# Moving the turn of the gates and spreading the bias products in the experts stage of a metaformer layer

## The chip, the core and the metric

The kernel runs on one core of a Trainium2 chip. The metric is the device time of one execution in microseconds (us); a run's time is that of the slowest core, and here there is only one. Several runs of the kernel are summed up by their median. One execution was taken with the hardware profiler, and all rows below come from that one.

The engines are named as the profile names them: PE is TensorE's matmuls and PEld its weight loads, DVE is VectorE, ACT is ScalarE, POOL is GpSimd, SP is SyncE. PE writes PSUM only; here DVE and ACT read it.

## The reference

One layer of a metaformer on an image of 4 x 64 channels x 128 x 128, in f32: a window attention with convolution and an MLP, and after it a mixture of experts on rows of 128 values. Only the second is touched. For every row of 128 values (a token; 32,768 of them):

```python
t = t + ffn(ln_t(t), router_w, router_b, expert_w, expert_b)

def ffn(x, router_w, router_b, expert_w, expert_b):      # 8 experts, 128 -> 128, the best 2 count
    router_probs = softmax(x @ router_w + router_b)
    top_p, top_i = top_k(router_probs, 2)
    top_p = top_p / sum(top_p)
    expert_out = einsum('bnd,edc->bnec', x, expert_w) + expert_b
    gathered = take_along_axis(expert_out, top_i[..., None], axis=2)
    return einsum('bnk,bnkc->bnc', top_p, gathered)
```

## The kernel before, in words

Five engines run five programs that meet at semaphores. Stage N normalises the input; then for each of 4 images come stages A, attention and C; last comes **the experts stage** (`d_step` in every program). It has 32 steps (`STEPS`) of 8 tiles (`G8`) of 128 tokens. It is pipelined four deep: `stages` hands each program the steps `cur`, `nxt`, `new` and `newest`, that is i, i+1, i+2 and i+3, and it runs 4 steps per turn of a loop (`Fori`, line 80). The order of the work is written out by hand, engine by engine:

- **SP** waits for both bias additions of a step, loads the rows four steps ahead (`d_load`, L481), then waits for the step's last sum and writes it out (`d_store`, L487).
- **DVE** (`d_step`, L1124): for `cur` two bias additions (`bias`, L1132: a PSUM bank plus the input rows into `d_acc`, four tiles each) and eight times `combine(t)` (L1144 to L1158: four multiplications of a tile's expert outputs 4 to 7 by their gates); for `nxt` the gating in four parts between them (`gating`: part 0 from L1079, part 1 from L1089, part 2 from L1101, part 3 from L1111 to L1122, whose last instruction stores the gates); for `newest` the moments (L947, L952).
- **POOL**: four sums `total(h)` of two tiles each (L1312 to L1318), and between the third and the fourth the small normalisation chain for `newest` (`ln_small`, L1189 to L1195).
- **ACT**: `norm(0)` and `norm(1)` apply that chain to `new` (L896, four tiles each), `scale(t)` (L884) multiplies expert outputs 0 to 3 by their gates, L912 stores the turned rows, L916 is the exponential of the gating, and L922 stores the turned gates.
- **PE**: eight times `experts(t)` (L738: a tile of rows by all 8 experts, two PSUM banks; it waits until `combine` and `scale` have freed the banks of tile t-2), the turning of `new`'s rows (L756), its logits (L772), the turning of the gates to 64 x 128 (L764), and two bias products (L747: the turned gates by the expert biases, four tiles each). The turned gates and both bias products use one PSUM bank, `DB`, one after the other: the gates are written when the second bias of the step ahead is added, the first product when ACT has copied the gates out, the second product when the first has been added.

PE's step in program order is: bias product 0, experts 0, bias product 1, experts 1, 2, 3, turning of the rows, experts 4 and 5, turning of `nxt`'s gates, experts 6, logits, experts 7. A tile of experts, a bias product and a turned row show as 4, 2 and 1 records in the trace. The logits of `new` also wait until `nxt`'s gates are stored (`d_g`, L770).

The lines that carry the order on PE and on DVE:

```python
if cur:                                             # PE, L743
    for h in range(2):
        pe.wait_ge(d_gte, cur.i + 2)                # the gates are copied out
        pe.wait_ge(d_bi, 2 * cur.i + h + 1)
        pe.matmul(DB, d_gT, d_eb[...], start=True, stop=True).then_inc(d_bm, 1)
        experts([h])
for t in range(G8):                                 # DVE, L1160
    if cur and t < 2:
        bias(t)
    if cur:
        combine(t)
    if t in (0, 1, 3, 4) and nxt:
        gating(nxt, (0, 1, 3, 4).index(t))
```

Of the kernel before, what the change touches and what calls it, by code (L numbers as in the profile page):

```python
# [11 lines left out]
P = 128  # L12
# [14 lines left out]
E = 8  # L27
# [7 lines left out]
G8 = 8  # L35
# [83 lines left out]
def build(nc, x, w_embed, g1, b1, w_qkv, conv_w0, conv_b0, conv_w1, conv_b1, w_proj, b_proj, g2, b2,  # L119
# [7 lines left out]
    with ExitStack() as ctx:  # L127
# [160 lines left out]
        def settle(eng):  # L288

            eng.sem_inc(s_settled, 1)  # L290
# [223 lines left out]
        def _(pe):  # L514
# [215 lines left out]
            def d_step(steps):  # L730
                cur, nxt, new, newest = steps

                def experts(ts):
                    for t in ts:
                        pe.wait_ge(d_cb, G8 * cur.i + t + 2)
                        pe.wait_ge(d_sc, G8 * cur.i + t + 2)
                        for h in range(2):
                            mm = pe.matmul(DY[t % 2][:, h, :], d_xT[:, cur.k, t, :],  # L738
                                           d_ew[:, 4 * h:4 * h + 4, :].rearrange("p e n -> p (e n)"),
                                           start=True, stop=True)  # L740
                        mm.then_inc(d_y, 1)

                if cur:  # L743
                    for h in range(2):
                        pe.wait_ge(d_gte, cur.i + 2)
                        pe.wait_ge(d_bi, 2 * cur.i + h + 1)
                        pe.matmul(DB, d_gT, d_eb[:, 4 * h:4 * h + 4, :].rearrange("p t n -> p (t n)"),  # L747
                                  start=True, stop=True).then_inc(d_bm, 1)
                        experts([h])
                    experts([2, 3])  # L750
                if new:
                    pe.wait_ge(d_nm, new.i + 3)
                    pe.wait_ge(d_xt, 2 * new.i + 1)
                    for h in range(2):
                        for t in range(4):
                            mm = pe.transpose(DT[h][:, P * t:P * t + P], d_xl[:, 4 * h + t, :], ident[:, :])  # L756
                        mm.then_inc(d_tr, 1)
                if cur:
                    experts([4, 5])
                if nxt:  # L760
                    pe.wait_ge(d_g, nxt.i + 2)
                    pe.wait_ge(d_bi, 2 * nxt.i + 1)
                    settle(pe)
                    pe.transpose(DB[0:E * G8, 0:P], d_gate[:, nxt.k % 2, :, :].rearrange("p t e -> p (t e)"),  # L764
                                 ident[:, :]).then_inc(d_gt, 1)
                if cur:
                    experts([6])
                if new:
                    pe.wait_ge(d_xt, 2 * new.i + 3)
                    pe.wait_ge(d_g, new.i + 1)  # L770
                    for t in range(G8):
                        mm = pe.matmul(DL[:, E * t:E * t + E], d_xT[:, new.k, t, :], d_rw, start=True, stop=True)  # L772
                    mm.then_inc(d_lg, 1)
                if cur:
                    experts([7])
# [5 lines left out]
        def _(act):  # L781
# [93 lines left out]
            def d_step(steps):  # L875
                cur, nxt, new, newest = steps

                def scale(ts):

                    for t in ts:  # L880
                        act.wait_ge(d_y, G8 * cur.i + t + 1)
                        act.wait_ge(d_out, G8 // 2 * cur.i + t // 2 + 2)
                        for e in range(E_ACT):
                            a = act.activation(d_scaled[:, e, t % 4, :],  # L884
                                               DY[t % 2][:, e // 4, P * (e % 4):P * (e % 4) + P],
                                               ACT.Copy, scale=d_gate[:, cur.k % 2, t, e:e + 1])
                        a.then_inc(d_sc, 1)

                def norm(h):

                    q = new.k % 2
                    if h == 0:
                        act.wait_ge(d_rs, new.i + 3)
                        act.wait_ge(d_tr, 2 * new.i + 1)
                    for t in range(4 * h, 4 * h + 4):
                        a = act.activation(d_xl[:, t, :], d_x[:, new.k, t, :], ACT.Identity,  # L896
                                           bias=lnr[:, q, 3, t:t + 1], scale=lnr[:, q, 1, t:t + 1])
                    if h == 1:
                        a.then_inc(d_nm, 1)

                if new:
                    norm(0)
                if cur:
                    scale([0])
                if new:
                    norm(1)
                if cur:
                    scale([1, 2, 3])
                if new:
                    for h in range(2):  # L910
                        act.wait_ge(d_tr, 2 * new.i + h + 2)
                        act.copy(d_xT[:, new.k, 4 * h:4 * h + 4, :].rearrange("p t n -> p (t n)"), DT[h]) \  # L912
                            .then_inc(d_xt, 1)
                if nxt:
                    act.wait_ge(d_df, nxt.i + 1)
                    act.activation(d_s[:, 1, :], d_s[:, 0, :], ACT.Exp).then_inc(d_e2, 1)  # L916
                if cur:
                    scale([4, 5])
                if nxt:
                    act.wait_ge(d_gt, nxt.i + 3)  # L920
                    act.wait_ge(d_bm, 2 * nxt.i + 1)
                    act.copy(d_gT, DB[0:E * G8, 0:P]).then_inc(d_gte, 1)  # L922
                if cur:
                    scale([6, 7])

# [4 lines left out]
        def _(dve):  # L930
# [193 lines left out]
            def d_step(steps):  # L1124
                cur, nxt, new, newest = steps

                def bias(h):

                    q = cur.k % 2
                    dve.wait_ge(d_st[q], DMA * (2 * cur.fill - 1 + cur.k // 2))  # L1130
                    dve.wait_ge(d_bm, 2 * cur.i + h + 2)
                    dve.tensor_tensor(d_acc[:, q, 4 * h:4 * h + 4, :].rearrange("p t n -> p (t n)"), DB,  # L1132
                                      d_x[:, cur.k, 4 * h:4 * h + 4, :].rearrange("p t n -> p (t n)"),
                                      ALU.add).then_inc(d_bi, 1)

                def combine(t):

                    q = cur.k % 2
                    dve.wait_ge(d_bi, 2 * cur.i + t // 4 + 2)
                    dve.wait_ge(d_y, G8 * cur.i + t + 1)  # L1140
                    dve.wait_ge(d_out, G8 // 2 * cur.i + t // 2 + 2)
                    acc, other = d_acc[:, q, t, :], d_scaled[:, E_ACT, t % 4, :]
                    half = (E - E_ACT) // 2
                    for m in range(half):  # L1144
                        before = 2 * (half - 1) * (G8 * cur.i + t) + 2 * (m - 1)
                        for z, s in enumerate((acc, other)):
                            e = E_ACT + 2 * m + z
                            y, g = DY[t % 2][:, e // 4, P * (e % 4):P * (e % 4) + P], d_gate[:, q, t, e:e + 1]
                            if m > 0:
                                dve.wait_ge(d_ac, before + z + 1)  # L1150
                            if m == 0 and z == 1:
                                ins = dve.tensor_scalar(s, y, g, None, ALU.mult)  # L1152
                            else:
                                ins = dve.scalar_tensor_tensor(out=s, in0=y, scalar=g, in1=s,  # L1154
                                                               op0=ALU.mult, op1=ALU.add)
                            if m < half - 1:
                                ins.then_inc(d_ac, 1)
                    ins.then_inc(d_cb, 1)  # L1158

                for t in range(G8):  # L1160
                    if cur and t < 2:
                        bias(t)
                    if cur:
                        combine(t)
                    if t == 0 and nxt:
                        dve.wait_ge(d_lg, nxt.i + 1)
                    if t in (0, 1, 3, 4) and nxt:
                        gating(nxt, (0, 1, 3, 4).index(t))
                    if t == 5 and newest:
                        q = newest.k % 2  # L1170
                        dve.wait_ge(d_ld[newest.k], DMA * newest.fill)
                        dve.wait_ge(d_rs, newest.i + 1)
                        moments([d_x[:, newest.k, i, :] for i in range(G8)], q, d_bn, d_mv, newest.i)
# [180 lines left out]
```

## Time and profile before

| | |
|---|---|
| median of 3 runs | 6278.98 us (6265.89 to 6281.08) |
| the profiled execution | 6276.12 us, of it the span of the core 6274.3 us |
| instructions | 106,957 |
| busy over the span | PE 89%, DVE 69%, ACT 61%, POOL 60% |
| mean granted clock of PE | 0.963 of full speed |

The shares are means over all stages. Times in rows are us from the start of the span. The experts stage is its last eighth: its first gates are turned at 5485.4 us and its last at 6243.7 us, and the span ends at 6274.3 us. In a timeline row the columns are start, duration (us), engine, line, operation, written tile <- read tiles, shape and count of records; the bracket at the end is the idle time of the engine just before and what ended it. Ends on PE are modelled, so the start of the next record on PE is the better end. PEclk is the granted clock: 1.00 is 2.4 GHz, 0.50 is 1.2 GHz, and there is nothing between but means of the two.

### The profile page before, as it was taken

The page shows a single profiled execution, that of the slowest core. Times are in us where ns is not written, and L with a number is a line of the kernel's source. Part 1 is how long each engine was busy: PE and PEld are TensorE (multiplying, and loading weights), DVE is VectorE, ACT ScalarE, POOL GpSimd, SP SyncE. Part 2 cuts the span into 40 slices and gives each one's busy share as a digit, 9 for nine tenths or more (in the row PEclk, how much of TensorE's full clock was granted, in tenths as well). Part 3 has the DMA queues.
Part 4 walks back from the last instruction along what each step waited for, and adds up shares of the span by engine and source line. Part 5 has one row for each costly group of instructions (what it writes and reads, how often), then busy time and mean ns, then how long its engine had stood idle before and what let it go on. Part 6 is the DMA issues. An engine that isn't in the chain of part 4 may idle for free. (4 is left out here: it accounts for less than half of the span.)

```text
span 6274.3 us, 106957 instructions
## 1 busy us (share of the span) xinstructions
PE 5612.9 (89%) x28078; PEld 1977.1 (32%) x28078; DVE 4342.1 (69%) x9217; ACT 3853.0 (61%) x8341; POOL 3750.5 (60%) x6810
## 2 busy tenths in 40 slices
PE   0699999897899999996999998969999989888888
PEld 0322222344222222443222223442222224334443
DVE  4577788554777887445778885547778865477776
ACT  6677777535577777336777774356777763355554
POOL 4677777313777776126777773147777751166666
PEclk9899999999899999998999999989999999899998
DMA  8111111111111111111111111111111111111111
GB/s 224 39 39 39 39 39 39 39 47 37 38 39 39 39 39 31 51 44 36 39 39 39 39 39 40 45 35 41 39 39 39 39 40 43 44 44 41 44 44 31
DMA packets 386492, 278.80 MB, mean 44 GB/s; under 512 B 88721, under 2 KB 352721, under 8 KB 386001
## 3 DMA queue, kind: packets, MB, share of 16 engines
q1 hardware_dynamic: 386000, 273.13, 18.6%
q8 instruction: 201, 3.29, 0.2%
q14 instruction: 291, 2.38, 0.1%
HBM read 86.17 MB, written 50.33 MB: 22 GB/s over the span
## 5 line engine op out<-in xcount | busy, mean ns | idle before, releaser
L984 DVE TENSOR_REDUCE mx<-ps 128x2 f32<-128x1024 f32 x2048 | 2413.4, 1221 | 738.8 <-PE ps L560 730.3
L828 ACT ACTIVATE work<-ps 128x512 f32<-128x512 f32 x4096 | 2227.8, 599 | 721.9 <-PE ps L572 687.7
L572 PE MATMUL ps<-work 98*128 98x512 f16 (+1 forms) x4096 | 1346.9, 385 | 32.4 <-ACT work L828 7.9
L1279 POOL TENSOR_TENSOR cv_acc<-cv_acc,cv_tmp 128x192 f32<-128x192 f32 (+1 forms) x1792 | 1126.5, 629 | 0.0
L582 PE MATMUL ps<-work,vaug 128*20 128x512 f32 x8192 | 1080.5, 599 | 36.5 <-ACT work L828 3.8
L1273 POOL TENSOR_SCALAR cv_tmp<-vT,cw 128x192 f32<-128x192 f32 (+1 forms) x2048 | 893.2, 439 | 319.7 <-POOL cv_acc L1279 319.7
L870 ACT ACTIVATE work<-ps,cols 128x512 f32<-128x512 f32 x512 | 351.8, 687 | 758.8 <-PE ps L678 755.3
L1189 POOL TENSOR_TENSOR lnr<-mv,konst 128x4 f32<-128x4 f32 (+1 forms) x320 | 64.0, 200 | 1135.5 <-DVE mv L952 1107.0
L560 PE MATMUL ps<-work 64*128 64x512 f16 x4096 | 633.3, 388 | 117.1 <-DMA work<-parts 80.2
L572 PEld LDWEIGHTS ps<-work 98*128 98x128 f16 (+1 forms) x4096 | 335.3, 97 | 1183.2 <-ACT work L828 736.1
L738 PE MATMUL ps<-work,att 128*128 128x512 f32 x1024 | 523.1, 653 | 22.9 <-DVE imgT L1154 22.9
L678 PE MATMUL ps<-imgT 128*128 128x512 f32 x1024 | 483.1, 594 | 3.8 <-DVE imgT L1048 3.6
L884 ACT ACTIVATE imgT<-ps,work 128x128 f32<-128x128 f32 x1024 | 291.9, 368 | 313.1 <-PE ps L738 312.9
L1267 POOL TENSOR_SCALAR cv_acc<-vT,cw,cb 128x256 f32<-128x256 f32 x256 | 140.5, 549 | 558.9 <-ACT vT L852 558.9
L947 DVE BATCH_NORM_STATS2 stat<-ps 128x6 f32<-128x128 f32 x1024 | 227.8, 285 | 278.3 <-PE ps L536 145.6
L1191 POOL TENSOR_TENSOR lnr<-lnr,konst 128x4 f32<-128x4 f32 (+1 forms) x320 | 362.8, 1134 | 25.1
L1242 POOL TENSOR_TENSOR parts<-qk_sb,parts 128x512 f16<-128x512 f32 x256 | 296.4, 1158 | 20.5
L592 PE MATMUL ps<-imgT,wqk 128*128 128x512 f32 x512 | 291.6, 653 | 8.0 <-ACTq L295 5.1
L560 PEld LDWEIGHTS ps<-work 64*128 64x128 f16 x4096 | 117.5, 94 | 547.7 <-issue 339.1
L582 PEld LDWEIGHTS ps<-work,vaug 128*20 128x20 f32 x8192 | 147.5, 97 | 439.0 <-ACT work L828 229.8
L536 PE MATMUL ps<-wemb,work 128*128 128x128 f32 x1024 | 146.0, 291 | 149.3 <-DMA work<-xn_scratch 149.3
L738 PEld LDWEIGHTS ps<-work,att 128*128 128x128 f32 x1024 | 193.2, 201 | 272.6 <-issue 211.3
(127 smaller groups left out, 6938.7 us busy)
## 6 DMA issues: line engine op xcount, KB each, us to landing
work<-parts SPq DMA_DIRECT2D x4096, 32.0 KB, 2.0
work<-in_x SPq DMA_DIRECT2D x32, 512.0 KB, 5.5
xn_scratch<-work SPq DMA_DIRECT2D x32, 512.0 KB, 4.3
work<-xn_scratch SPq DMA_DIRECT2D x128, 128.0 KB, 2.6
imgT<-xn_scratch SPq DMA_DIRECT2D x128, 128.0 KB, 2.8
imgT<-in_x SPq DMA_DIRECT2D x128, 128.0 KB, 2.7
x_scratch<-imgT SPq DMA_DIRECT2D x128, 128.0 KB, 2.3
att<-x_scratch SPq DMA_DIRECT2D x32, 512.0 KB, 4.5
```

Of the source, the lines that this page charges most:

```text
L560: mm = pe.matmul(SM[p][:, odd, :], qcat[lo:lo + PAIRS, t.M.q, head(j), P * i:P * i + P], kcat[lo:lo + PAIRS, t.M.q, head(j), :], start=Tru ...
L572: pe.matmul(ST[u % 2], kcat[0:depth_of(j), t.T.q, head(j), P * i:P * i + P], qcat[0:depth_of(j), t.T.q, head(j), :], start=True, stop=True ...
L582: mm = pe.matmul(O[32 * j:32 * j + VW, :], vaug[:, win.v, 2 * (g % 2) + g // 2, j, :], probs[:, (NH * g + j) % 8, :], start=(g == 0), stop ...
L678: pe.matmul(CF[f % 2], fc1[:, P * f:P * f + P], c_mT[:, M.k % 2, :], start=True, stop=True) \
L738: mm = pe.matmul(DY[t % 2][:, h, :], d_xT[:, cur.k, t, :], d_ew[:, 4 * h:4 * h + 4, :].rearrange("p e n -> p (e n)"), start=True, stop=True)
L828: act.activation(probs[:, u % 8, :], ST[u % 2], ACT.Exp).then_inc(s_exp, 1)
L870: act.activation(c_g[:, M.k % 4, f, :], CF[f % 2], ACT.Gelu, bias=BF1[f]).then_inc(c_gl, 1)
L984: dve.tensor_reduce(mx[:, t.M.q % 2, :, 0, 2 * g + p], SM[p], AX.X, ALU.max, negate=True) \
L1191: pool.tensor_tensor(to[:, 1, 0:n], to[:, 0, 0:n], NHALF[:, 0:n], ALU.pow).then_inc(step, 1)
L1242: pool.tensor_tensor(part[:, 1, :], qk_sb[:, :], part[:, 0, :], ALU.subtract).then_inc(s_lo, 1)
L1273: pool.tensor_scalar(tmp[n % 2][cut], src, wgt, 0.0, ALU.mult, ALU.add).then_inc(s_cvc, 1)
L1279: pool.tensor_tensor(acc[cut], acc[cut], tmp[(n - 1) % 2][cut], ALU.add).then_inc(s_cvc, 1)
```

## The change

On PE the gates of a step are turned at the beginning of that same step, ahead of experts 0, where before they were turned in the middle of the step ahead, between experts 5 and 6. Experts 0 and 1 come next, then bias product 0, experts 2, bias product 1, experts 3. On ACT the copy of the turned gates moves likewise, from between `scale(5)` and `scale(6)` of the step ahead to behind `norm(0)` and ahead of `scale(0)` of their own step. On DVE part 0 of the gating comes first in the step, the first bias addition follows it, and the second stands ahead of `combine(4)`, where it stood ahead of `combine(1)`. No instruction is added or taken away.

```diff
@@ PE
                 if cur:
+                    pe.wait_ge(d_g, cur.i + 2)
+                    pe.wait_ge(d_bi, 2 * cur.i + 1)
+                    settle(pe)
+                    pe.transpose(DB[0:E * G8, 0:P], d_gate[:, cur.k % 2, :, :].rearrange("p t e -> p (t e)"),
+                                 ident[:, :]).then_inc(d_gt, 1)
+                    experts([0, 1])
                     for h in range(2):
                         pe.wait_ge(d_gte, cur.i + 2)
                         pe.wait_ge(d_bi, 2 * cur.i + h + 1)
                         pe.matmul(DB, d_gT, d_eb[:, 4 * h:4 * h + 4, :].rearrange("p t n -> p (t n)"),
                                   start=True, stop=True).then_inc(d_bm, 1)
-                        experts([h])
-                    experts([2, 3])
+                        experts([2 + h])
...
                 if cur:
                     experts([4, 5])
-                if nxt:
-                    pe.wait_ge(d_g, nxt.i + 2)
-                    pe.wait_ge(d_bi, 2 * nxt.i + 1)
-                    settle(pe)
-                    pe.transpose(DB[0:E * G8, 0:P], d_gate[:, nxt.k % 2, :, :].rearrange("p t e -> p (t e)"),
-                                 ident[:, :]).then_inc(d_gt, 1)
                 if cur:
                     experts([6])
@@ ACT
                 if new:
                     norm(0)
                 if cur:
+                    act.wait_ge(d_gt, cur.i + 3)
+                    act.wait_ge(d_bm, 2 * cur.i + 1)
+                    act.copy(d_gT, DB[0:E * G8, 0:P]).then_inc(d_gte, 1)
                     scale([0])
...
                 if cur:
                     scale([4, 5])
-                if nxt:
-                    act.wait_ge(d_gt, nxt.i + 3)
-                    act.wait_ge(d_bm, 2 * nxt.i + 1)
-                    act.copy(d_gT, DB[0:E * G8, 0:P]).then_inc(d_gte, 1)
                 if cur:
                     scale([6, 7])
@@ DVE
                 for t in range(G8):
-                    if cur and t < 2:
-                        bias(t)
+                    if t == 0 and nxt:
+                        dve.wait_ge(d_lg, nxt.i + 1)
+                        gating(nxt, 0)
+                    if cur and t in (0, 4):
+                        bias(t // 4)
                     if cur:
                         combine(t)
-                    if t == 0 and nxt:
-                        dve.wait_ge(d_lg, nxt.i + 1)
-                    if t in (0, 1, 3, 4) and nxt:
+                    if t in (1, 3, 4) and nxt:
                         gating(nxt, (0, 1, 3, 4).index(t))
```

## Rows read from the trace of the kernel before

**Rows 1.** The turning of the gates (L764): all of its instructions, and what released it

```profile
L764 PE MATMUL ps<-ident,work x32: 270/271/394, 5485.4 to 6243.7; 128*64 128x128 f32 x32
...
  DVE work L1122: 64.8, 32
```

**Rows 2.** Stretches: length, busy time (instructions) of PE, PEld, DVE, ACT, POOL; PEclk

```profile
5485.43:6243.73 758.30, 666.65 (x1875) 310.54 (x1876) 565.12 (x2112) 413.18 (x1346) 492.71 (x730) 0.92 0.15 41
5600.00:5700.00 100.00, 85.21 (x256) 39.29 (x257) 80.12 (x302) 57.92 (x189) 68.39 (x102) 0.98 0.15 42
5700.00:5800.00 100.00, 90.63 (x242) 42.18 (x240) 70.98 (x267) 53.12 (x173) 63.94 (x96) 0.86 0.15 42
```

**Rows 3.** Timeline of PE, one step at the high clock

```profile
5907.72 5.42 PE L738 MATMUL ps<-work,att 128*128 128x512 f32 x12
...
5914.90 3.70 PE L738 MATMUL ps<-work,att 128*128 128x512 f32 x8 [0.89 <-DVE imgT L1154]
5920.55 0.27 PE L764 MATMUL ps<-ident,work 128*64 128x128 f32 x1 [1.94 <-DVE work L1122]
5920.79 1.95 PE L738 MATMUL ps<-work,att 128*128 128x512 f32 x4
5922.58 1.85 PE L772 MATMUL ps<-work,att 128*128 128x8 f32 x16
5924.28 1.96 PE L738 MATMUL ps<-work,att 128*128 128x512 f32 x4
5926.18 1.12 PE L747 MATMUL ps<-work 64*128 64x512 f32 x2
...
5930.20 5.42 PE L738 MATMUL ps<-work,att 128*128 128x512 f32 x12
```

**Rows 4.** Timeline of DVE, the same step

```profile
5909.12 0.69 DVE L1132 TENSOR_TENSOR work<-ps,att 128x512 f32<-128x512 f32 x1
...
5921.13 0.34 DVE L1154 SCALAR_TENSOR_TENSOR imgT<-ps,work,imgT 128x128 f32<-128x128 f32 x1
...
5924.48 0.34 DVE L1154 SCALAR_TENSOR_TENSOR imgT<-ps,work,imgT 128x128 f32<-128x128 f32 x1
5926.29 0.35 DVE L1154 SCALAR_TENSOR_TENSOR work<-ps,work 128x128 f32<-128x128 f32 x1 [1.46 <-PE ps L738]
...
5927.34 0.69 DVE L1132 TENSOR_TENSOR work<-ps,att 128x512 f32<-128x512 f32 x1
5929.35 0.35 DVE L1154 SCALAR_TENSOR_TENSOR work<-ps,work 128x128 f32<-128x128 f32 x1 [1.32 <-PE ps L738]
...
5930.39 0.21 DVE L1079 TENSOR_TENSOR work<-ps,work 128x64 f32<-128x64 f32 x1
...
5931.64 0.69 DVE L1132 TENSOR_TENSOR work<-ps,att 128x512 f32<-128x512 f32 x1
```

**Rows 5.** Timeline of PE, other steps: the beginning of experts 1 to 3, and one slow tile

```profile
5835.45 5.42 PE L738 MATMUL ps<-work,att 128*128 128x512 f32 x12
...
5859.63 5.42 PE L738 MATMUL ps<-work,att 128*128 128x512 f32 x12
...
5949.16 3.76 PE L738 MATMUL ps<-work,att 128*128 128x512 f32 x4
...
5959.31 5.42 PE L738 MATMUL ps<-work,att 128*128 128x512 f32 x12
...
5982.99 5.42 PE L738 MATMUL ps<-work,att 128*128 128x512 f32 x12
```

**Rows 6.** Waits of DVE in the experts stage: total us, times, longest us

```profile
DVE work L1132 <- issue: 16.5, 6, 2.9
```

**Rows 7.** The chain of waits at a turn of the loop: start us, us, what

```profile
5880.54 2.55 issue
5883.09 0.09 DVEq L80
```

**Rows 8.** Timeline of POOL, the same step: beginning of total(2), last instruction of the normalisation

```profile
5921.61 0.72 POOL L1312 TENSOR_TENSOR imgT<-imgT 128x256 f32<-128x256 f32 x1 [2.01 <-DVE imgT L1154]
...
5927.44 0.20 POOL L1195 TENSOR_TENSOR lnr<-lnr,konst 128x8 f32<-128x8 f32 x1
```

**Rows 9.** Timeline of ACT, the same step: the copy of the gates, norm(0)

```profile
5920.86 0.26 ACT L922 COPY work<-ps 64x128 f32<-64x128 f32 x1 [1.07 <-PE ps L764]
...
5927.76 1.65 ACT L896 ACTIVATE work<-att,lnr 128x128 f32<-128x128 f32 x4 [0.33 <-POOL lnr L1195]
```

**Rows 10.** norm(0) and norm(1) (L896) in the stage: what ended ACT's waits (us, times)

```profile
  POOL lnr L1195: 30.3, 16
```

**Rows 11.** Timeline of SP's queue, one step

```profile
5908.89 0.39 SPq L487 DMA_DIRECT2D out<-work  x1
5910.06 0.38 SPq L481 DMA_DIRECT2D att<-x_scratch  x1
```

**Rows 12.** DMA issues of the stage: count, KB each, median us to landing

```profile
att<-x_scratch SPq DMA_DIRECT2D x32, 512.0 KB, 4.5
```

## The prediction

> **What bounds the kernel now.** I began with the turning of the gates, since that is what moves. It runs 32 times, and between the first and the last lie 31 steps of 24.46 us (758.3 / 31); PE waited for DVE's last gating instruction every time [rows 1]. The change touches this stage alone. 0.3% of the time is 19 us, about what a measurement of this kernel can tell from no change; that is 0.6 us per step.
>
> The timeline of PE shows a clean step at the high clock: from experts 1 at 5907.72 to experts 1 at 5930.20, 22.48 us, of which PE waits only 0.89 ahead of experts 4 and 1.94 ahead of the gates [rows 3]. DVE in the same step waits 1.46 and 1.32 for PE [rows 4]. So neither engine is the bound by itself; a ring is. The gates stored on DVE release PE's gate turn, experts 6, logits, experts 7, bias product 0 and experts 0 (8.8 us from 5920.55 to 5929.35), and these release DVE's combine(0), from which DVE works without a long stop to the next gates.
>
> The remaining 1.98 us per step (24.46 - 22.48), 61 us over 31 steps, has two causes. One is PE's clock. A tile of experts takes 1.8 us at 2.4 GHz and 3.7 at 1.2 GHz [rows 3, 5]; over the steps the granted clock averages 0.92, and parts of the stage differ, 0.98 against 0.86 [rows 2]. With two levels, 0.92 means that 16% of 758 us ran at half speed, which loses up to 0.08 x 758 = 61 us of PE work. Steps with a short fall take 24.2 us (5835.45 to 5859.63), with a long one 29.1 (5930.20 to 5959.31) [rows 3, 5]. The rows show the fall behind the 1.94 us wait for the gates. The other cause is the turn of the loop: every fourth step DVE issues nothing for about 2.5 us ahead of bias 0 [rows 7]; six such waits sum to 16.5 [rows 6]. On the step one costs 5982.99 - 5959.31 - 22.48 = 1.2 us [rows 3, 5], since DVE would have waited part of it. So 6 x 1.2 = 7 us is the loop, and 61 - 7 = 54 us, 1.75 per step, is the clock's toll.
>
> **The change part by part.** The number of instructions stays. What changes is who waits for whom.
>
> *The old ring opens.* Experts 6 no longer stands behind the gate turn, so the 1.94 us wait goes. Next late on PE are the logits, which still wait for the stored gates, but experts 6 (1.79 us) now runs in that time.
>
> *A new ring closes.* Bias 0, ahead of combine(0) on DVE, needs bias product 0; this now needs the gates' copy on ACT, which stands behind norm(0); norm(0) needs POOL's normalisation, which stands behind total(2); and total(2) needs combine(5). That norm(0) comes just when POOL releases it is seen already: 0.33 us of wait in the clean step, 16 such waits in the stage [rows 9, 10]. Before, nothing urgent stood behind it. The ring by rows, from the end of combine(5) at 5921.13 + 0.34 = 5921.47:
>
> - total(2) and the normalisation on POOL, until norm(0) starts at 5927.76: 6.29 us [rows 4, 8, 9];
> - norm(0) 1.65 [rows 9], the copy 0.26 [rows 9] and handing over, estimated at 0.04 from the 0.04 between gate turn and copy: 0.30;
> - bias product 0, 1.12 [rows 3], and handing over 0.08: 1.2;
> - DVE from bias 0 to the end of combine(5). The stretch from 5909.12 to 5921.47 holds one bias, combine(1) to combine(5) and gating parts 1 to 3: 12.35. To it come the other bias, 0.63, and combine(0), 1.04 (5929.35 to 5930.39): 14.02 [rows 4].
>
> Sum 23.46 us, against 22.48: **+1.0 us per clean step**, over 29 steps whose copy stands behind a norm(0): +29 us.
>
> *Gating part 0* (1.25 us, 5930.39 to 5931.64 [rows 4]) goes ahead of bias 0 and costs nothing: DVE ends combine(7) about 4.4 us after combine(5) (moments and combine(6) last to 5924.82, so 3.35, and combine(7) 1.05 [rows 4]), and bias 0 can't start before 9.4 (6.29 + 1.65 + 0.30 + 1.2). In the gap of 5.0 us lie part 0 and, every fourth step, the 2.55 us of the loop: 3.8 in sum. So the loop's 7 us go: **-7 us**. Without that gap part 0 would cost its 1.25.
>
> *The second bias* only changes its place on DVE. SP's load four steps ahead waits for it and is issued some 9 us later in the step; it lands in 4.5 us [rows 12] and is read by the moments a whole step later, so over 15 us of cover remain. SP's store is queued behind that load's wait, but now goes out ahead of it anyway (5908.89 against 5910.06 [rows 11]).
>
> *Ends.* The last two steps have no norm(0); there bias 0 waits for experts 1 and bias product 0 behind combine(7) (1.8 + 1.2 us), where before bias and wait took 2.0: +1 each, **+2 us**.
>
> *The clock.* The trace of before can't show how it behaves with other gaps. PE's waits in the new step, by the same ring: 0.5 ahead of experts 0 (combine(6) ends 3.35 after combine(5), experts 7 and the gate turn at 2.9), 1.2 ahead of bias product 0, 1.8 ahead of experts 2 (bias 0 and combine(0) behind bias product 0), 0.4 ahead of experts 6: 3.9 us against 2.83 now. Two of them, 3.0 us, lie close together with only the product between, which reads 64 rows. The bounds are no toll at all (54 us less) and twice the toll (54 more). I take the toll unchanged, 0, since there is more idle time but PE has more slack behind it: between experts 2 and experts 6 it is up to 1 us ahead of DVE. The row nearest to the new gap is the 1.94 us wait, which does bring falls in some steps and not in others.
>
> In rows, then, idle pieces of PE go with falls. The Trainium skill ("TensorE: Matmul & The Clock Gate", section "A second HAM failure mode: psum-queue depth-cycling") speaks against this change: where PE idles briefly but often between groups of matmuls, it says, the clock swings between its levels, and the loss is paid at each swing. By that rule the toll would grow with the idle pieces, from two to four per step, and the sum would be that of the second case below.
>
> Sum: 29 - 7 + 2 + 0 = +24 us on the profiled execution's 6276.1 (its span of 6274.3 and 1.8 around it; 2.9 under the median of the runs): **6300 us**.
>
> **The rivals.**
>
> 1. *The clock stops falling* (faster). If the 1.94 us wait is what lets it fall, and neither piece around the bias product does, the toll's 54 us go: 6246. It decides at bias product 0: PEclk stays at 1.00 behind it. For it: each new piece is shorter than 1.94. Against: the two together are longer, and little lies between.
> 2. *The clock falls in most steps*, from the same place. With a toll twice as large: 6354. For it: 3.9 us of waits, 3.0 of them around one small product. Against: PE's slack behind it hides a part.
> 3. *The normalisation isn't late*: POOL gets to it sooner, and bias product 0 waits for experts 1 alone. Then DVE's ring is moments and combine(6) 3.35, experts 0 and 1 3.6, product 1.2, DVE 14.02 and 0.1 of handing over: 22.3 us. -0.2 x 29 = -6, +2, and the loop mostly hidden, -3: 6269, no measurable change. Against it stands the 0.33 us wait for POOL [rows 9].
>
> That the change does nothing (the same order in effect) I rule out: the order on three engines differs in every step.
>
> **How the numbers follow.** My case as worked out, with the toll within some 20 us of today's: 0.47, a third of it within 0.3%. Rival 1: 0.17. Rival 2: 0.17. Rival 3, or a toll that falls by half (6273): 0.19, nearly all within 0.3%. So slower 0.31 + 0.17 = 0.48, same 0.16 + 0.18 = 0.34, faster 0.18. The likeliest case's own range is 6280 to 6320. For 8 in 10 the range reaches from just below rival 1 to just short of rival 2, 6243 to 6350; what lies outside is most of rival 2 and the ends of rival 1.
>
> **What would show it.** In the changed trace ACT's copy of the gates starts when norm(0) ends; bias product 0 waits for ACT by about 1.2 us; experts 2 wait about 1.8 for combine(0); DVE idles about 3.8 us ahead of bias 0 and no longer waits there longer at a turn of the loop; clean steps take 23.5 us; a mean PEclk near 0.92. Clean steps at 22.3 would show the new ring wrong; a PEclk of 0.98 or 0.85 would show the toll wrong.

## The result, and the profile after

The changed kernel takes 6339.84 us (median of 4 runs, 6336.23 to 6341.91), beside 6280.03 for the kernel before (6265.89 to 6289.75): 60 us more, a ratio of 1.0099 (95% interval 1.0085 to 1.0113). The profiled execution took 6336.23, its span is 6334.4 us.

The gates' turn, now in line 747, and the mean clock between its first and its last instruction (columns as in [rows 1, 2]):

```profile
L747 PE MATMUL ps<-ident,work x32: 272/273/401, 5487.8 to 6307.1; 128*64 128x128 f32 x32
```

```profile
5487.83:6307.10 819.27, 698.35 (x1868) 304.71 (x1869) 551.04 (x2103) 406.74 (x1350) 491.88 (x732) 0.87 0.13 38
```

The 31 steps between last 26.43 us each (819.27 / 31) instead of 24.46: 61 us, so all of the loss lies here. PEclk fell from 0.92 to 0.87. Taken step by step, from one turn of the gates to the next, PEclk is below 1.00 in 16 of the 31 steps of the kernel before and in 28 of the 31 of the changed one.

A clean step on PE, as in [rows 3] (L753 is the bias product, L738 the experts, L771 the logits):

```profile
5940.75 3.70 PE L738 MATMUL ps<-work,att 128*128 128x512 f32 x8
5945.47 1.12 PE L753 MATMUL ps<-work 64*128 64x512 f32 x2 [1.02 <-ACT work L905]
5948.73 1.98 PE L738 MATMUL ps<-work,att 128*128 128x512 f32 x4 [2.14 <-DVE imgT L1152]
5950.65 1.12 PE L753 MATMUL ps<-work 64*128 64x512 f32 x2
...
5958.68 1.98 PE L738 MATMUL ps<-work,att 128*128 128x512 f32 x4 [0.69 <-DVE imgT L1152]
5960.50 1.85 PE L771 MATMUL ps<-work,att 128*128 128x8 f32 x16
...
5964.40 3.70 PE L738 MATMUL ps<-work,att 128*128 128x512 f32 x8
```

From experts 0 to experts 0 it is 23.65 us, against 22.48. The 1.94 us wait for the gates is gone; in its place PE waits 1.02 for ACT's copy ahead of bias product 0 and 2.14 for DVE behind it. The chain that makes bias product 0 late, on POOL (total(2) begins, the normalisation ends), on ACT (norm(0), the copy) and on DVE (bias 0), as in [rows 8, 9, 4]:

```profile
5937.48 0.72 POOL L1311 TENSOR_TENSOR imgT<-imgT 128x256 f32<-128x256 f32 x1 [2.57 <-DVE imgT L1152]
...
5943.31 0.20 POOL L1194 TENSOR_TENSOR lnr<-lnr,konst 128x8 f32<-128x8 f32 x1
```

```profile
5943.62 1.65 ACT L895 ACTIVATE work<-att,lnr 128x128 f32<-128x128 f32 x4 [1.93 <-POOL lnr L1194]
5945.18 0.24 ACT L905 COPY work<-ps 64x128 f32<-64x128 f32 x1
```

```profile
5946.63 0.69 DVE L1130 TENSOR_TENSOR work<-ps,att 128x512 f32<-128x512 f32 x1 [4.00 <-PE ps L753]
```

One starts where the other ends, from total(2) at 5937.48 to bias 0 at 5946.63. DVE stands idle for 4.00 us. A short and a long fall of the clock, to be compared with [rows 5]:

```profile
5860.95 3.70 PE L738 MATMUL ps<-work,att 128*128 128x512 f32 x8
...
5868.93 3.39 PE L738 MATMUL ps<-work,att 128*128 128x512 f32 x4 [2.13 <-DVE imgT L1152]
...
5886.01 3.70 PE L738 MATMUL ps<-work,att 128*128 128x512 f32 x8
...
5893.99 3.78 PE L738 MATMUL ps<-work,att 128*128 128x512 f32 x4 [2.13 <-DVE imgT L1152]
5897.70 2.07 PE L753 MATMUL ps<-work 64*128 64x512 f32 x2
...
5913.78 3.70 PE L738 MATMUL ps<-work,att 128*128 128x512 f32 x8
```

Experts 2 behind the long wait takes 3.4 or 3.8 us instead of 1.9. With a short fall the step is 25.06 us (5860.95 to 5886.01), with a long one 27.77 (5886.01 to 5913.78).

The loop's six waits are still there, ahead of gating part 0 now, but inside DVE's idle time (columns as in [rows 6]):

```profile
DVE work L1077 <- issue: 15.6, 6, 2.7
```

### The profile page after: what moved, and what is told of

Read it like the earlier page. It is cut to its first block and busy times, and to the rows that moved or that the text cites. A ratio compares the mean times of both kernels' runs of the same rounds, so it can differ in the third digit from the quotient of the medians.

```text
span 6334.4 us, 106940 instructions
## 1 busy us (share of the span) xinstructions
PE 5641.7 (89%) x28078; PEld 1973.9 (31%) x28078; DVE 4327.6 (68%) x9217; ACT 3846.0 (61%) x8341; POOL 3748.7 (59%) x6810
## 5 line engine op out<-in xcount | busy, mean ns | idle before, releaser
L738 PE MATMUL ps<-work,att 128*128 128x512 f32 x1024 | 556.0, 682 | 93.5 <-DVE imgT L1152 90.2
L738 PEld LDWEIGHTS ps<-work,att 128*128 128x128 f32 x1024 | 199.0, 210 | 382.0 <-DVE imgT L1152 191.9
L1241 POOL TENSOR_TENSOR parts<-qk_sb,parts 128x512 f16<-128x512 f32 x256 | 296.3, 1158 | 20.5
```

The costliest lines, as they stand in the source:

```text
L738: mm = pe.matmul(DY[t % 2][:, h, :], d_xT[:, cur.k, t, :], d_ew[:, 4 * h:4 * h + 4, :].rearrange("p e n -> p (e n)"), start=True, stop=True)
L1241: pool.tensor_tensor(part[:, 1, :], qk_sb[:, :], part[:, 0, :], ALU.subtract).then_inc(s_lo, 1)
```

## The experiments

Two causes were to be told apart: the ring over POOL and norm(0), which lengthens every clean step, and the clock, which turns a wait of PE into slow tiles behind it. "Filled" kernels issue matmuls whose results nobody reads into a wait of PE; they write PSUM columns that the next real product overwrites or nobody uses. Each ratio is to the kernel before, run again beside it. Its median was 6280.05 us (19 runs) beside the copy ahead of norm(0), both waits filled, the filled kernel before and the DVE part alone, and 6277.48 us (13 runs) beside the other four.

### The ring: the copy ahead of norm(0)

```diff
+                if cur:                                   # ACT
+                    act.wait_ge(d_gt, cur.i + 3)
+                    act.wait_ge(d_bm, 2 * cur.i + 1)
+                    act.copy(d_gT, DB[0:E * G8, 0:P]).then_inc(d_gte, 1)
                 if new:
                     norm(0)
                 if cur:
-                    act.wait_ge(d_gt, cur.i + 3)
...
                     scale([0])
```

> The changed kernel with ACT's copy of the turned gates ahead of norm(0) instead of behind it. If the ring through POOL and norm(0) sets the clean step of the changed kernel (23.65 us), bias product 0 no longer waits for ACT (1.02 us before), the clean step falls to about 22.5 and the time by 29 x 1.1 = 33 us, to about 6307 with the clock's toll of 86 us unchanged, and lower still if one wait of 2.1 us brings fewer falls than the pair of waits. If bias product 0 is held by the gate turn or by experts 1 in truth, the time stays at 6340.

6293.73 us (10 runs, 6279.25 to 6308.87; the profiled execution is the slowest of them); ratio to before 1.0019 (1.0010 to 1.0029). The timeline of PE and the stretch:

```profile
5930.63 3.70 PE L738 MATMUL ps<-work,att 128*128 128x512 f32 x8
5934.26 1.12 PE L753 MATMUL ps<-work 64*128 64x512 f32 x2
5937.52 1.98 PE L738 MATMUL ps<-work,att 128*128 128x512 f32 x4 [2.14 <-DVE imgT L1153]
...
5953.19 3.70 PE L738 MATMUL ps<-work,att 128*128 128x512 f32 x8
```

```profile
5486.90:6279.70 792.80, 699.06 (x1868) 307.53 (x1869) 538.47 (x2103) 406.09 (x1350) 491.89 (x732) 0.87 0.14 39
```

Bias product 0 follows experts 1 at once, and the clean step is 22.56 us: 1.09 less, as the ring demands. The wait behind the product is 2.14, as in the changed kernel. The time falls by 46 us by the medians, 13 more than the 33 expected, and by 27 between the profiled executions (6336.23 - 6308.87). The PEclk of 0.87 is that of the slowest of the ten runs: over the whole program the granted clock is 0.956 in this run and up to 0.962 in the others, against 0.955 to 0.957 in the changed kernel. So the 46 us aren't the ring alone. The ring is worth 30 us (under "Both cures together"); the rest is a part of the clock's toll, which went with the wait ahead of the product, the case that the expectation had as "lower still".

### The ring from its other end: the normalisation ahead of total(2)

```diff
                 if cur:                                   # POOL
-                    for h in range(3):
+                    for h in range(2):
                         total(h)
...
                 if cur:
+                    total(2)
                     total(3)
```

> The changed kernel with POOL's normalisation chain ahead of total(2) instead of behind it; ACT and PE as in the changed kernel. If the ring runs through total(2), the chain ends about 1.1 us sooner, bias product 0 waits no longer for ACT, the clean step falls from 23.65 to about 22.6 and the time to 6295 to 6310, as with the copy ahead. If POOL isn't in the ring, it stays at 6340; if moving total(2) back makes the sums the bound, it is slower.

6285.88 us (10 runs, 6282.88 to 6294.35), 1.0016 (1.0007 to 1.0026). ACT's order is the changed kernel's here. On PE:

```profile
5915.66 3.70 PE L738 MATMUL ps<-work,att 128*128 128x512 f32 x8
5919.29 1.12 PE L753 MATMUL ps<-work 64*128 64x512 f32 x2
5922.55 1.98 PE L738 MATMUL ps<-work,att 128*128 128x512 f32 x4 [2.14 <-DVE imgT L1152]
...
5938.22 3.70 PE L738 MATMUL ps<-work,att 128*128 128x512 f32 x8
```

The wait for ACT is gone and the clean step is 22.56 us again. Two edits on two engines, each of which cuts the chain total(2), normalisation, norm(0), copy at another link, give the same step. The time came out 9 us under the range, with a PEclk of 0.89 in the stage; its ten runs lie inside those of the copy ahead of norm(0). Here too a part of the toll went.

### The clock: both waits filled

```diff
+                def fill(n):                              # PE
+                    for _ in range(n):
+                        pe.matmul(DT[0], d_xT[:, cur.k, 0, :], d_ew[:, 0:4, :].rearrange("p e n -> p (e n)"),
+                                  start=True, stop=True, skip_group_check=True)
...
                     experts([0, 1])
+                    fill(1)
                     for h in range(2):
...
                                   start=True, stop=True).then_inc(d_bm, 1)
+                        if h == 0:
+                            fill(2)
                         experts([2 + h])
```

> The changed kernel with matmuls whose results nobody reads in PE's two waits: one (about 0.9 us) ahead of bias product 0, two (about 1.7 us) behind it. If the idle pieces around bias product 0 bring the clock down, the granted clock of the stage rises from 0.87 to 0.97 or more, every step becomes a clean one of 23.65, and the time falls by up to 86 us, to 6254 to 6275. If the clock falls for another reason, or if the steps are long because of the ring alone, the time stays at 6340 or rises by what the added work delays (up to 0.3 us per step, 10 us).

6248.17 us (6245.81 to 6250.43), 0.9951 (0.9935 to 0.9968): 92 us under the changed kernel, with more work on PE, and 6 under the range expected.

```profile
5484.60:6217.00 732.40, 694.74 (x2054) 311.76 (x2055) 550.26 (x2103) 407.66 (x1350) 492.95 (x732) 1.00 0.15 42
```

```profile
5915.86 1.02 PE L745 MATMUL ps<-work,att 128*128 128x512 f32 x2
5917.05 1.12 PE L759 MATMUL ps<-work 64*128 64x512 f32 x2 [0.18 <-ACT work L913]
5918.11 1.98 PE L745 MATMUL ps<-work,att 128*128 128x512 f32 x4
5920.31 1.98 PE L738 MATMUL ps<-work,att 128*128 128x512 f32 x4 [0.22 <-DVE imgT L1160]
```

PEclk is 1.00 over the whole stretch. The fillers (L745) take up the two waits to 0.18 and 0.22 us, and the mean step is 732.40 / 31 = 23.63, the clean step of the changed kernel. The ring is untouched; what went is the clock's toll.

### Which of the two waits

The same with `fill(0)` ahead of bias product 0, so only the second wait is filled.

> The changed kernel with matmuls whose results nobody reads only in the second wait (two, about 1.7 us, behind bias product 0); the wait of 1.0 us ahead of it stays empty. If the two waits bring the clock down only together, nearly all of the toll goes here too: 6248 to 6265. If the wait ahead of the product does it alone, the toll stays and the time is above 6300.

6247.11 us (6246.49 to 6247.93), 0.9954 (0.9937 to 0.9970), a microsecond under the range; PEclk 1.00:

```profile
5487.90:6218.80 730.90, 668.36 (x1993) 300.06 (x1994) 550.76 (x2103) 407.64 (x1350) 492.92 (x732) 1.00 0.15 42
```

```profile
5895.99 1.12 PE L759 MATMUL ps<-work 64*128 64x512 f32 x2 [1.03 <-ACT work L913]
```

The wait of 1.03 us ahead of the product is still in its trace and brings no fall by itself. With the copy ahead of norm(0) the wait behind the product is the only one of the two, and most of the toll is there: 76 us (6293.73 - 6217.59, from "Both cures together"), against 93 in the changed kernel (6339.84 - 6247.11). So it is the wait for combine(0) behind bias product 0 that decides. The pair isn't needed, though the wait ahead of the product adds some 17 us to what the other brings.

### The clock of the kernel before

```diff
                     experts([4, 5])                       # PE
+                    fill(2)
                 if nxt:
                     pe.wait_ge(d_g, nxt.i + 2)
```

> The kernel before with two matmuls whose results nobody reads (about 1.3 us together) between experts 5 and the turn of the gates, where PE waits 1.94 us. If that wait brings the clock down, the granted clock of the stage rises from 0.92 to 0.98 or more and the time falls by up to 54 us, to 6226 to 6245. If not, it stays at 6280, or rises a little in the steps that are late already.

The fillers have 384 columns each and write unused columns of the logits' bank. 6225.42 us (6224.74 to 6226.38), 0.9915 (0.9898 to 0.9931): 55 us under the kernel before, at the lower end of the range.

```profile
5483.20:6194.00 710.80, 656.27 (x2000) 310.52 (x2000) 564.48 (x2113) 414.78 (x1346) 493.04 (x730) 0.98 0.16 43
```

The toll that the prediction read out of the mean step (54 us) is there, and its place is the wait for the gates, now 0.67 us long:

```profile
5922.23 0.27 PE L770 MATMUL ps<-ident,work 128*64 128x128 f32 x1 [0.67 <-DVE work L1128]
```

PEclk is 0.98 and not 1.00. Besides the first step, which begins at the low clock in every run, four steps still have a fall, all at a turn of the loop, where PE waits 1.6 us ahead of bias product 1. One of them, with three tiles that take 6.99 us instead of 5.42:

```profile
5677.24 1.20 PE L752 MATMUL ps<-work 64*128 64x512 f32 x2 [1.61 <-DVE work L1138]
5678.36 6.99 PE L738 MATMUL ps<-work,att 128*128 128x512 f32 x12
```

Such a step lasts 25.7 to 25.9 us; the two turns of the loop without a fall take 24.2. So some 7 us of toll are left in this kernel, and by the medians the whole toll of the kernel before is about 61 us.

### Both cures together

The copy ahead of norm(0), and `fill(2)` behind bias product 0.

> The changed kernel with both: the copy of the gates ahead of norm(0), and two matmuls whose results nobody reads (about 1.7 us) behind bias product 0. If ring and clock are separate costs that add up, this is the changed kernel with the copy ahead (6294) less its toll of some 86 us: 6208 to 6223, with a granted clock of 0.97 or more over the stage and clean steps of 22.5 us. If the two are one cost seen twice, it stays near 6248, the filled kernel's time.

6217.59 us (6215.36 to 6220.06), 0.9908 (0.9892 to 0.9925). The stretch is at full clock, 702.30 / 31 = 22.65 us per step:

```profile
5483.90:6186.20 702.30, 666.67 (x1993) 300.22 (x1994) 538.20 (x2103) 406.92 (x1350) 493.22 (x732) 1.00 0.15 44
```

The ring's 30 us (6247.11 - 6217.59) come on top of the clock's. They are two costs, and with the second wait filled they add up.

### The DVE part alone

The kernel before with the DVE part of the diff; PE and ACT untouched.

> The kernel before with the DVE part of the change alone (gating part 0 first in the step, second bias ahead of combine(4)); PE and ACT keep their order. If the new ring on PE and ACT and the clock carry the whole loss, this is within 10 us of 6280: combine(1) then waits for experts 1 behind bias product 1 about as long as part 0 and the second bias took there. If the DVE order costs time by itself, it is slower by a part of the 60 us.

6287.00 us (10 runs, 6278.94 to 6296.58), 1.0010 (1.0001 to 1.0020). The total is as expected, but for other reasons than I gave:

```profile
5926.87 5.42 PE L738 MATMUL ps<-work,att 128*128 128x512 f32 x12
...
5939.87 0.27 PE L764 MATMUL ps<-ident,work 128*64 128x128 f32 x1 [2.50 <-DVE work L1122]
...
5949.39 1.12 PE L747 MATMUL ps<-work 64*128 64x512 f32 x2 [0.85 <-DVE work L1132]
5950.44 5.42 PE L738 MATMUL ps<-work,att 128*128 128x512 f32 x12
```

```profile
5485.40:6260.00 774.60, 647.28 (x1875) 297.97 (x1875) 571.18 (x2112) 413.15 (x1346) 492.52 (x730) 0.94 0.14 40
```

Gating part 0 ahead of bias 0 makes bias product 1 wait 0.85 us, with experts 1 to 3 queued behind it, and the clean step is 23.57 us, 1.1 longer. A smaller toll hides most of that (PEclk 0.94, with longer waits for the gates, 2.50). So the DVE order costs 1.1 us per clean step as long as experts 1 stands behind bias product 1.

### A version below both

With the copy ahead of norm(0) the ring left is combine(6), experts 0, experts 1, bias product 0, bias 0. Experts 1 has no business in it:

```diff
-                    experts([0, 1])                       # PE; ACT's copy ahead of norm(0) as above
+                    experts([0])
                     for h in range(2):
...
-                        experts([2 + h])
+                        experts([1, 2] if h == 0 else [3])
```

> The changed kernel with the copy ahead of norm(0) and with bias product 0 between experts 0 and experts 1 (the second still between experts 2 and 3). If the ring that is left runs over experts 0, experts 1 and bias product 0 to bias 0, it loses the 1.8 us of experts 1; clean steps take 20.5 to 21 us, PE's wait of 2.1 us ahead of experts 2 nearly goes, and the clock with it stays high: 6160 to 6190, below both kernels. If another ring of 22.5 us takes over, it is no faster than 6225 to 6290.

6192.73 us (6191.65 to 6195.32), 0.9868 (0.9852 to 0.9884): 85 us under the kernel before, 147 under the changed one, with no filler. It is 3 us above the range. The stretch and a clean step:

```profile
5486.20:6165.80 679.60, 622.71 (x1869) 279.33 (x1870) 524.33 (x2103) 404.47 (x1350) 493.44 (x732) 0.98 0.16 45
```

```profile
5906.30 1.98 PE L738 MATMUL ps<-work,att 128*128 128x512 f32 x4
5908.21 1.12 PE L753 MATMUL ps<-work 64*128 64x512 f32 x2
5909.26 1.98 PE L738 MATMUL ps<-work,att 128*128 128x512 f32 x4
5912.00 1.96 PE L738 MATMUL ps<-work,att 128*128 128x512 f32 x4 [0.75 <-ACT imgT L883]
...
5927.64 1.98 PE L738 MATMUL ps<-work,att 128*128 128x512 f32 x4
```

21.34 us, not quite 20.5 to 21: experts 2 now waits 0.75 us for scale(0), which stands behind norm(0) on ACT. The wait for combine(0) is gone, and the clock is up at 0.98. With DVE's idle time gone the loop's turn shows again: of the six steps that have one, five take about 24.6 us, with one fall of the clock, and one takes 22.95 without a fall.

## Why the prediction was right, and where it wasn't

The direction was right, and the time lies in the stated range of 6243 to 6350 us, but not in 6280 to 6320, the likeliest case's own. The sum gave +24 us, and +60 came. The ring was worked out; that the range held is luck in part, since it only held by the width left for other sizes of the clock's toll.

**The new ring** was right in place and size. The forecast was 23.46 us for a clean step and 1.0 more than before; measured are 23.65 and 1.17. The links were there one by one: norm(0) released by POOL (a wait of 1.93), the copy behind it, bias product 0 waiting 1.02 for ACT (forecast 1.2), DVE idle for 4.00 (3.8). Cut at ACT or at POOL, the step falls to 22.56 (the DVE ring by itself was put at 22.3).

**The loop's turn** was right: its waits, 15.6 us in sum, lie inside DVE's idle time, and in the kernel with the second wait filled all steps from the second to the 28th last 23.66 to 23.69 us from one turn of the gates to the next, with a loop's turn in them or without.

**Ring, loop and ends together** were put at 29 - 7 + 2 = +24 us. The two filled kernels are 6248.17 - 6225.42 = 22.8 us apart. With the 7 us of toll that the filled kernel before still has, it is about +29, and with the measured 1.17 in the sum it is 34 - 7 + 2 = +29 too.

**The clock** is the step that failed: "I take the toll unchanged, 0". The toll was 6280.05 - 6225.42 = 54.6 us before and some 7 more that the filler left, about 61; after, it is 6339.84 - 6248.17 = 91.7. That is about +31 us, which with the 29 makes the 60. (The prediction's reading from the steps, 54, was near.) A part of the reason I gave holds: behind the new wait PE has slack. A short fall costs 1.4 us (25.06 - 23.65) where it cost 1.7. Of the long falls two of like length can be compared, PEclk 0.81 in a step of the kernel before and 0.82 in one of the changed kernel:

```profile
6018.40:6045.85 27.45, 24.61 (x62) 11.73 (x62) 18.60 (x70) 13.48 (x44) 16.20 (x24) 0.81 0.14 39
5701.31:5729.09 27.78, 23.79 (x63) 10.29 (x61) 18.29 (x71) 13.28 (x44) 16.14 (x25) 0.82 0.14 39
```

They cost 5.0 us (27.45 - 22.48) before and 4.1 (27.78 - 23.65) after. But falls came in 28 steps instead of 16, and the clock was low far more of the time: 0.92 over 758 us means 121 us at 1.2 GHz, 0.87 over 819 means 213. This is the second rival, "the clock falls in most steps", from the place it named, with half the toll again rather than twice. I had the two waits around bias product 0 in the sum, 3.0 us long (3.16 measured), but gave that rival 0.17 since I took the old 1.94 us wait as the nearest row. The rule of the Trainium skill that was weighed there ("TensorE: Matmul & The Clock Gate", "A second HAM failure mode: psum-queue depth-cycling") had the sign right: the lost time grew. It wasn't in the main the number of the idle pieces, though: filling one of them was enough, and with the other one gone 76 us of toll stayed.

The rival that ended faster (no falls) was wrong at the point it named, the tiles behind bias product 0, which ran at 3.4 to 3.8 us. The third (normalisation not late) was wrong by ACT's wait of 1.93 us for POOL.

What stays open is why the wait behind the bias product brings more falls (PEclk 0.87) than the one ahead of the gates did (0.92). It is 0.2 us longer, but length alone doesn't explain it: with the DVE part alone the wait for the gates was 2.50 and PEclk 0.94, and in both kernels steps with a fall and steps without one have waits of the same length (1.94 before, 2.14 after). What else differs is what runs around the wait: ahead of it a product that reads 64 rows instead of a full tile of experts, behind it full tiles instead of the gates' turn, one tile and the logits. When in the step the wait comes differs as well. No run changed one of these alone.

## What to carry to other kernels

When a step is moved, write down the whole ring from its input round to itself, through every in-order engine that it is queued on: here a copy of 0.26 us became critical only because it was put behind a normalisation that nothing urgent had needed before. Price the clock as a cost of its own, from steps with and without a fall, and ask of each new wait of PE that is as long as those here (1.6 to 2.5 us) whether the clock falls behind it. A few matmuls into such a wait tell at once how much of a stage's time is the clock, before any reordering.

## What was not expected of the hardware

Work that nobody reads made both kernels faster: two matmuls per step, 1.45 us of PE time in a wait of 1.94, gave 55 us, and 1.98 us in a wait of 2.14 gave 92 to 93. A wait of 1.03 us in the same step brought no fall. And ten runs of one kernel whose clock falls in many steps spread by 30 us (6279.25 to 6308.87), where four of a kernel without falls lie within 5 (6245.81 to 6250.43). Falls alone don't make that spread: four runs of the changed kernel, with a fall in nearly every step, lie within 6 (6336.23 to 6341.91).
